# Scale operations, row norms and solved-row copies in another order in a delta-rule stage

## The diff under test

On ScalarE the copies of the solved rows (`spread_u`) go ahead of the masks of columns 8 to 16, and `roots` goes ahead of `silus_v(g, 0)`. On VectorE `norms` goes from behind the convolution of v3 (after substitution step 7) to between those of v1 and v2 (after step 6), and the four `scale` operations, which stood behind steps 8, 9, 10 and 11, stand behind steps 8, 9, 13 and 16. What is computed stays as it was.

```diff
--- before.py
+++ after.py
@@ -1160,13 +1160,11 @@
                 if nxt:
                     tap_first(g, "q", 0)
                     tap_first(g, "k", 0)
-                if cur:
-                    masks(k, 8, 16)
                 if prev:
                     for i in range(NV):
                         spread_u(k, i)
                 if cur:
-                    masks(k, 16, 24)
+                    masks(k, 8, 24)
                 if nxt:
                     betas(k)
                     tap_first(g, "q", 1)
@@ -1192,8 +1190,8 @@
                     silus(g, 3)
                     tap_first(g, "v", 2)
                     tap_first(g, "v", 3)
+                    roots(k)
                     silus_v(g, 0)
-                    roots(k)
                 if prev:
                     outer(k, 2)
                 if nxt:
@@ -1306,6 +1304,8 @@
             def scales_out(k):
                 R.used(dve, 0, f"{k}.total")
                 V.reciprocal(oscale[:], opow[:]).then_inc(os_ready, 1)
+
+            SCALE = {8: 0, 9: 1, 13: 2, 16: 3}
 
             for k in range(-1, NG + 1):
                 prev, cur, nxt = k >= 1, 0 <= k < NG, k + 1 < NG
@@ -1337,12 +1337,12 @@
                         convolve(g, "v", 0)
                     if nxt and s == 6:
                         convolve(g, "v", 1)
+                        norms(k)
                         convolve(g, "v", 2)
                     if nxt and s == 7:
                         convolve(g, "v", 3)
-                        norms(k)
-                    if nxt and s in (8, 9, 10, 11):
-                        scale(g, s - 8)
+                    if nxt and s in SCALE:
+                        scale(g, SCALE[s])
                     if prev and s == 9:
                         scales_out(k)
     return st.taken
```

## The computation

```python
h = _rms(x, attn_norm_w)
q = silu(silu(_causal_dwconv(h @ Wq.T, conv_q)))   # 4 taps; k and v alike
...
q = _l2norm(q.reshape(B, T, nh, hd))               # 32 heads of 16; k alike
beta = jax.nn.sigmoid(h @ Wbeta.T)
def step(S, inp):                                  # over the 32 tokens
    kt, qt, vt, bt = inp
    err = jnp.einsum('bhvk,bhk->bhv', S, kt) - vt
    S = S - bt[..., None, None] * err[..., None] * kt[..., None, :]
    o = jnp.einsum('bhvk,bhk->bhv', S, qt)
    return (S, o)
...
o = _rms(o, out_norm_w) @ Wout.T
```

## Where the time went without the edit

| what | before |
|---|---|
| time, median of 3 | 3221.47 us |
| profiled execution: time, span | 3223.19 us, 3221.4 us |
| mean granted TensorE clock | 0.926 |
| busy: TensorE, VectorE, ScalarE, GpSimd | 2801.9, 1976.9, 1467.2, 1016.9 us |
| from 960.30 to 1087.00 us, busy: TensorE, VectorE, ScalarE, GpSimd | 108.62, 111.06, 89.01, 64.99 us of 126.70 |
| the same stretch, granted TensorE clock | 0.91 |

### One profiled run, no edit

How to read it: one execution, slowest core, us unless ns; L and a number is a source line. 1 busy time by engine, 2 the same in 40 slices (tenths; PEclk the granted TensorE clock), 3 DMA queues, 4 the chain that set the end, 5 groups by cost and what they waited for, 6 DMA issues and landing times. The chain is left out here.

```text
span 3221.4 us, 66765 instructions
## 1 busy us (share of the span) xinstructions
PE 2801.9 (87%) x26968; PEld 1507.3 (47%) x26968; DVE 1976.9 (61%) x2992; ACT 1467.2 (46%) x2442; POOL 1016.9 (32%) x712
## 2 busy tenths in 40 slices
PE   6999999386888888888745999999999699999997
PEld 3444444143444444444422444444444366666665
DVE  3444444359978989789881444544452466666665
ACT  2222222375766766767612422222221365666565
POOL 0000000116627438347370000000000276677765
PEclk9999999687988988989865999999999899999999
DMA  6999898200000000000004032322210111111110
GB/s 240 332 331 326 290 332 286 91 14 1 2 28 9 22 28 2 28 23 7 15 14 164 14 116 79 118 79 100 97 47 7 63 40 36 39 39 39 39 36 30
DMA packets 126429, 290.27 MB, mean 90 GB/s; under 512 B 30496, under 2 KB 35360, under 8 KB 122112
## 3 DMA queue, kind: packets, MB, share of 16 engines
q1 hardware_dynamic: 122752, 261.91, 23.4%
q10 hardware_dynamic: 3456, 25.17, 2.4%
HBM read 245.02 MB, written 42.01 MB: 89 GB/s over the span
## 5 line engine op out<-in xcount | busy, mean ns | idle before, releaser
L814 POOL TENSOR_TENSOR b_tmp<-b_L,b_U 128x496 f32<-128x496 f32 (+30 forms) x248 | 253.2, 1021 | 510.8 <-ACT b_L L1058 492.0
L2017 POOL TENSOR_TENSOR d_zb<-d_za 128x1024 f32<-128x1024 f32 x32 | 75.5, 2358 | 1046.3 <-DVE d_za L2073 1046.3
L860 PE MATMUL b_e<-b_hT,b_wqkv 128*128 128x512 f16 x1152 | 285.6, 395 | 35.0 <-DVE b_hT L1241 24.0
L1302 DVE TENSOR_TENSOR b_U<-b_U,b_tmp 128x1488 f32<-128x1488 f32 (+30 forms) x248 | 283.1, 1141 | 8.6
L816 POOL TENSOR_TENSOR b_U<-b_U,b_tmp 128x496 f32<-128x496 f32 (+30 forms) x248 | 279.5, 1127 | 19.4
L1300 DVE TENSOR_TENSOR b_tmp<-b_L,b_U 128x1488 f32<-128x1488 f32 (+30 forms) x248 | 267.1, 1077 | 13.6 <-ACT b_L L1058 8.0
L1526 PE MATMUL c_r<-c_hT,c_g_pair 128*128 128x512 f16 x1056 | 254.1, 392 | 13.1 <-DVE c_hT L1691 13.1
L1700 DVE SCALAR_TENSOR_TENSOR c_av<-c_r,c_sg 128x512 f32<-128x512 f32 x88 | 60.9, 692 | 303.2 <-PE c_r L1526 246.7
L1526 PE MATMUL c_r<-c_hT,c_u_pair 128*128 128x512 f16 x1056 | 242.6, 379 | 0.0
L1526 PE MATMUL c_d<-c_d_pair,c_aT 128*128 128x512 f16 x1056 | 241.0, 379 | 0.0
L1882 PE MATMUL d_m<-s_region,d_xiT 128*128 128x512 bf16 x1024 | 228.2, 381 | 3.7 <-ACT d_xiT L1996 2.4
(11 more groups left out here) (236 smaller groups left out, 5600.3 us busy)
## 6 DMA issues: line engine op xcount, KB each, us to landing
a_cT<-in_ctxT SPq DMA_DIRECT2D x128, 512.0 KB, 9.6
a_cn<-in_ctx SPq DMA_DIRECT2D x128, 512.0 KB, 9.3
a_x_ln<-in_x SPq DMA_DIRECT2D x8, 1024.0 KB, 16.1
a_cw<-in_ctx SPq DMA_DIRECT2D x128, 64.0 KB, 9.8
a_x_res<-in_x SPq DMA_DIRECT2D x32, 256.0 KB, 11.2
x<-a_x_out SPq DMA_DIRECT2D x32, 256.0 KB, 10.9
b_xg<-x SPq DMA_DIRECT2D x8, 1024.0 KB, 5.4
om<-b_hT SPq DMA_DIRECT2D x32, 256.0 KB, 2.0
```

What stands on the lines that cost most here:

```text
L814: nc.gpsimd.tensor_tensor(tmp[:, QV, s + 1:S, :], lo, us, ALU.mult).then_inc(pool_prod, 1)
L860: mm = pe.matmul(p[:], w_qkv[:, a, i, n, c * P:(c + 1) * P], hp[:, b, n, :], start=(n + a + b == 0), stop=(n == DC - 1 and a == 1))
L1302: V.tensor_tensor(U[:, 0:QV, s + 1:S, :], U[:, 0:QV, s + 1:S, :], tmp[:, 0:QV, s + 1:S, :], ALU.subtract).then_inc(sub, 1)
L2017: nc.gpsimd.tensor_tensor(o[:, :, 0, :], a[:, :, 0, :], a[:, :, 1, :], ALU.add).then_inc(bf, 1)
```

## Timing with the edit

Run time stayed within half a per cent, down by 0.43%.

The changed kernel takes 3210.14 us (median of 10 runs, 3202.19 to 3216.99); the kernel before takes 3222.02 us in as many (3220.20 to 3230.53). The ratio is 0.9957, with a 95% interval of 0.9946 to 0.9969: faster by 0.43%. Ratios here are taken over all the runs of a comparison and are not exactly the quotients of the medians. The profiled execution has a span of 3208.0 us.

A forecast was written before the change was run, and what follows sets the result against it. VectorE was taken to bound the steady group, idling only for the spreads. Six steady groups give 12 us, less about 2 (first group) and 1 (prologue), leaving about 9: 3212.5 us, range 3204 to 3221.

The forecast's parts named there:

- VectorE gets to low_rows about 9 us sooner and cannot go on there: Steady group: moved scales fill VectorE's wait, reaching low_rows about 9 us before 1079.49; it then waits for ScalarE's rows.
- the norms' move makes power late by 1.1 us: Steady group, TensorE: v3's convolution ends 4.4 us later, delaying outer(3), so power starts about 1.1 us later.
- and all grams with it: Steady group, TensorE: every Gram product starts about 1.1 us later because power does.
- 2.0 us for each steady group: Steady groups: low_rows ends near 1080.0 instead of 1082.2, next substitution starts about 2.0 us sooner; six groups give 12 us.
- the first group loses about 2 us and the prologue about 1 us: First group: short waits, scale(3) becomes late, costing about 2 us; prologue loses about 1 us to norms ahead of v2.
- the way to the other side: Every group: late scale(3) delays masks and gram(3), low_rows ends some 1 us later; near 3229 us; slower given 0.11.
- norms ahead of v2: Prologue: norms placed before v2's convolution were the reason given for a loss of about 1 us.
- The sum: Whole kernel: 12 us from six steady groups, less about 2 us first group and 1 us prologue, leaves about 9 us.

## Review

### Why the prediction was right, and which term was mis-sized

**The main cause.** scale(c) is VectorE's scale operation for channel block c of the next group. Moving scale(2) and scale(3) behind substitution steps 13 and 16 makes the kernel faster, and alone it does all of it: 3210.01 us against 3225.34, ratio 0.9950 (0.9936 to 0.9963), where the full change measures 0.9957 (0.9946 to 0.9969). Before, VectorE stood idle 8.14 and 3.85 us in a group (10.5 and 3.85 in two groups of six) until TensorE had spread the factors of blocks 2 and 3, and the steps behind came that much later. Now five more steps run in that time.

**Forecast: VectorE gets to low_rows about 9 us sooner and cannot go on there.** So it was. low_rows is VectorE's part of the normalised rows of the group after the next. VectorE waits 7.4 us ahead of it for ScalarE's part in each of groups 1 to 5. low_rows starts 115.23 us into a group that had it at 119.15. VectorE gets there 7.9 to 11.5 us sooner than before in these five groups. With the scale operations moved alone, in a group with gram(0) where it was before, 12.0 us of wait became 1.6 and 7.4 us came back as this new one, which leaves 3.0. The chain that ends there keeps its length: ScalarE's rows start 40.0 us behind gram(0), the first Gram product, in both kernels.

**Forecast: the norms' move makes power late by 1.1 us.** power is the TensorE product that sums the squares which ScalarE forms in outer(3), for the output of the group before; the total products use its result. power starts at 65.85 us instead of 64.76. The reason given also shows: silus_v(1) waits 7.33 us for v3's convolution, outer(3) follows it, and the table load of 1.28 us has left that place. The Trainium skill, "ScalarE: Activation LUTs", section "What ACT_TABLE_LOAD costs", has about 1283 ns for the load; by that figure the trace agrees.

**The step that failed: "and all grams with it".** The forecast made every Gram product 1.1 us late because power is, and took 1.1 us a group off the gain. The 1.1 us do not reach gram(0). With outer(3) put ahead of silus_v(1), power started about 2 us sooner, and the total products still started at 69.84 us, against 69.83 in a group of the changed kernel with the same late clock and 69.96 in such a group before. Between power and them stand the spreads of block 1. The last of these need a bank that VectorE's scale(0) frees, which came at 67.8 us in both, and scale(0) had not moved (65.2 us into the group). From there on TensorE's clock decides. In the changed kernel out(0), the product ahead of gram(0), takes 3.68 us where the granted clock is 1.00 (2.4 GHz), and 5.8 to 6.3 us where it is 0.50 (1.2 GHz) until shortly before its end. gram(0) starts 75.2 us (four groups) or 77.5 to 77.8 us (two) into the groups before, and 74.3 us (two) or 77.5 to 77.8 us (four) after. With extra products that held the clock at 1.00, out(0) took 3.68 us in all six groups. The Trainium skill, "TensorE: Matmul & The Clock Gate", section "Part 1: The HAM clock gate (the "warmup" mystery)", says that the throttled state is the default and that activity releases it. This trace agrees: in the changed kernel the clock fell to 0.50 at 1136.8 us, in a gap of 2.64 us between products of 32x32x32, with TensorE busy 3.04 of the 5.00 us before, and it rose to 1.00 in the next group at 1283.6 us, behind 5.00 us of work without a gap (from 1276.91 us).

**The mis-sized term: 2.0 us for each steady group.** In groups 1 to 5 the traces give a simpler account, the same in every kernel that was run: a group lasts 51.5 us from gram(0)'s start where the scale operations stand behind steps 8 to 11, and mostly 48.4 to 48.6 us (49.2 at most) where they stand behind 8, 9, 13 and 16. For example 75.23 + 51.47 = 126.70 before, and 74.25 + 48.46 = 122.71 after. That is 3.0 us by the scale operations, where the forecast had some 3.1 and took 1.1 off for power: the term came out at 3.0 and not 2.0 because the 1.1 us are not there. The last group with a scale operation, k = 6, was counted like the others, but has no low_rows to wait at. From gram(0)'s start it went from 48.85 to 42.32 us, a saving of 6.5 us, some of it lost to a later clock.

**Forecast: the first group loses about 2 us and the prologue about 1 us.** The first group lost 2.9 us (116.69 to 119.55). Its waits ahead of scale(2) and scale(3) were under 1 us before, so there the moved operations are late: scale(3) starts at 92.4 us instead of 83.8, and ScalarE's rows, at the end of that chain, at 110.8 instead of 102.7. This is the way to the other side that the forecast named for every group, and it came in this group alone; in the steady ones scale(3) starts 18.9 us behind gram(0) in both kernels. From the last long run of convolutions to the first substitution the prologue went from 72.54 to 74.07 us, 1.5 us more. With the norms' move alone it took 73.99 us and with the scale operations alone 72.59, but with outer(3) put first, where norms are moved too, 72.40. Up to scale(3) only 0.2 us of the 1.5 are lost (46.50 to 46.70 us). In the two kernels with the long prologue, and in none of the others, TensorE's clock was at 0.50 behind that (from 689.6 to 693.0 and from 692.5 to 695.9 us). So the sign came as forecast, and the reason given, norms ahead of v2, is not shown.

**The sum.** Predicted were 9 us. By the profiled executions it is 15.2 us in five groups and 6.5 in the sixth, 21.7 us, less 2.9 for the first group and 1.5 for the prologue, less 3.2 us because the clock came back late in four of six groups after and in two of six before: 14.1 us, and the last substitution starts 14.1 us sooner (1579.41 against 1593.53 us). The medians differ by 11.9 us. That 9 came so near is in part luck: the steady groups were taken 9.7 us too low, and the clock, for which the forecast had no term, gave 3.2 us of that back.

**The other parts.** The early norms with roots cost time when they are alone (3232.31 against 3225.34 us, 1.0026, 1.0016 to 1.0037). In part this is because norms then also wait for the roots (1.4 to 1.6 us in three groups, about 0.5 us of it left at gram(0)). The larger part goes with the clock, which in the trace came back late in five groups of six and not in two; why the move should do that is not shown. The earlier copies of the solved rows give nothing alone (1.0000, 0.9990 to 1.0009), although TensorE does its beta products 2.9 us sooner; power then starts at 64.7 us into a group as before. In the changed kernel TensorE's projections wait 37.4 us in nine waits for banks that the convolutions free. Without the moves of norms and roots the rest measures 0.9949 (0.9935 to 0.9962), which can't be told from the full change.

**What stays open.** What puts the clock's return early in some groups and late in others isn't known; no run set it without moving something else. With the scale operations alone moved, in which nothing ahead of gram(0) changes within a group, it was late in four groups of six.

### What to carry to other kernels

Where an engine stands idle until another has made its input, put independent steps of its own ahead of the wait, and then ask where it will stop next: here most of 12.0 us of wait was filled and 3.0 us a group came out, since the next stop, ScalarE's rows, was only that far off. Measure from the event that starts the limiting chain (here gram(0)) to the group's end; in the changed kernel that length was 48.4 to 48.5 us in groups 1 to 5, while the whole group's varied by 3.5 us. Take apart a change of several moves before building on it: one of these three does the work, one gives nothing and one costs time by itself.

### What the runs showed of the hardware

The granted clock of TensorE is not the same from group to group in one execution, although the work is. In the changed kernel out(0), eight products of 128x512 in fp32, took 3.68 us in groups 2 and 3 and 5.8 to 6.3 us in the other four. gram(0) came 3.2 to 3.6 us later in these, and groups 1, 4 and 5 were longer by as much, with all engines behind it. In the kernel before, four of six groups stood in between: the clock came back 66.2 to 66.8 us into the group, fell again at 69.6 to 70.2, about where out(0) began, and was back at 73.0 to 73.6 us. out(0) took 5.1 to 5.4 us there.

The times of one kernel spread over 10 to 20 us from run to run (3202.19 to 3216.99 us in ten runs of the changed kernel, 3217.48 to 3237.43 us in 21 of the kernel before). Six groups at some 3 us each could account for most of it; that link is an estimate, as only one execution of each kernel has a trace. The mean granted clock of each run points the same way: it is 0.928 in the fastest of the ten runs and 0.923 in the slowest, and 0.926 and 0.917 in the fastest and the slowest of the 21.
